# Two graph layers in split fp32: the value's bias leaves the value and joins the context, as bias times row sum

### What is the reference?

```python
# layers 0 and 1
u = einsum('bid,bjd->bij', h, h) / temper
a = softmax(u, axis=-1)
delta = a * adjacency_matrix
attn = delta / (sum(delta, axis=-1, keepdims=True) + 1e-10)
hl = h @ wl.T + b_l
hs = h @ ws.T + b_s
hr = h @ wr.T + b_r
ctx = einsum(attn * upper, hl) + diag_a[..., None] * hs + einsum(attn * lower, hr)
o = (ctx - mean) / sqrt(var + LN_EPS) * g + beta        # then relu
...
# layers 2 and 3
u = u_left * adj_tri + u_left * diag_mask + u_right * swapaxes(adj_tri, 1, 2)
delta_exp_u = exp(u) * adj
attention = delta_exp_u / (sum(delta_exp_u, axis=2, keepdims=True) + 1e-10)
h_lin = einsum('bsh,oh->bso', h, W_lin[l]) + b_lin[l]
ctx = matmul(attention, h_lin)
h = relu(_layer_norm(ctx, ln_a[l], ln_b[l]))            # std with ddof=1, eps 1e-3
```

### Which lines change?

The values are split straight from their bank: ScalarE copies the high part, VectorE subtracts it from the bank for the low part, and only then is the bank free. `biased` and GpSimd's part in it are gone. The columns beside the values now hold 1, 0 for the left side and 0, 1 for the right, so a soft context carries two row sums, in both soft layers; VectorE adds to the context, tile by tile, the left bias times the left sum and the right bias times the right sum. Layer 1 then takes its denominator in the same way as layer 0, and loses its accumulated sum and reciprocals. In the explicit layers VectorE forms the undivided context plus bias times row sum, ScalarE's division is gone, and the denominator enters at the norm's epsilon.

```diff
-GAIN_AT, SUM_AT = (0, 1, 1, 2), (3, 4, 5, 5)
+GAIN_AT, SUM_AT = (0, 1, 1, 2), (4, 5, 5, 5)
...
-        empties = {"T": relu_done, "U": exp_done, "M": mlo_done, "V": biased_done, "HS": hs_done,
+        empties = {"T": relu_done, "U": exp_done, "M": mlo_done, "V": vlo_done, "HS": hs_done,
...
-                        width = DX if l in PLAIN else D
                         if i == 0 and (b, l) == (0, 0):
                             pe.wait_ge(ones_done.sem, ones_done.at(it, 0))
-                        split_product(dst[:, 0:width], [(athi[:, a, cols], atlo[:, a, cols], vhi[:, v, 0:width], vlo[:, v, 0:width])
+                        split_product(dst[:, 0:DX], [(athi[:, a, cols], atlo[:, a, cols], vhi[:, v, :], vlo[:, v, :])
                                                         for a, v in pairs], parts_ready if i == 0 else None).then_inc(full["C"].sem, 1)
...
             def value_hi(b, l, i, it):
                 dst = vhi[:, i, 0:D] if l in SOFT else linhi[:, i, 0:D]
-                act.wait_ge(biased_done.sem, biased_done.at(it, (b, l, i)))
-                act.activation(dst, biased[:, biased_done.index[(b, l, i)] % RING, :], ACT.Copy).then_inc(vhi_done.sem, 1)
+                act.wait_ge(full["V"].sem, full["V"].at(it, (b, l, i)))
+                act.activation(dst, source_of("V", b, l, i)[:, 0:D], ACT.Copy).then_inc(vhi_done.sem, 1)
...
-                    if not soft:
-                        for t in range(NT):
-                            act.wait_ge(rrec_done.sem, rrec_done.at(it, (b, l, t)))
-                            act.activation(n[:, t, :], source_of("C", b, l, t)[:, 0:D], ACT.Copy,
-                                           scale=vecs["rec"][:, b, l, t:t + 1]).then_inc(ectx_done.sem, 1)
...
-            def add_bias(b, l, i, it):
-
-                slot = i // NT if l in SOFT else 2
-                dve.wait_ge(full["V"].sem, full["V"].at(it, (b, l, i)))
-                if i % NT == 0:
-                    dve.wait_ge(bias_in[slot].sem, bias_in[slot].at(w_turn(it, l), l))
-
-                dve.wait_ge(vhi_done.sem, vhi_done.at(it, (b, l, i), RING))
-                dve.wait_ge(vlo_done.sem, vlo_done.at(it, (b, l, i), RING))
-                dve.tensor_tensor(biased[:, biased_done.index[(b, l, i)] % RING, :], source_of("V", b, l, i)[:, 0:D],
-                                  bias[:, slot, :], ALU.add).then_inc(biased_done.sem, 1)
+            def value_lo(b, l, i, it):
+                hi, dst = (vhi[:, i, 0:D], vlo[:, i, 0:D]) if l in SOFT else (linhi[:, i, 0:D], linlo[:, i, 0:D])
+                dve.wait_ge(vhi_done.sem, vhi_done.at(it, (b, l, i)))
+                dve.tensor_tensor(dst, source_of("V", b, l, i)[:, 0:D], hi.bitcast(F32), ALU.subtract).then_inc(vlo_done.sem, 1)
...
-                        add_bias(b, l, i, it)
+                        value_lo(b, l, i, it)
                         if i == 0 and (b, l) == (0, 0):
-                            dve.memset(vhi[:, :, D:DX].bitcast(F32), 1.0)
+
+                            for side in range(2):
+                                rows = slice(side * NT, (side + 1) * NT)
+                                dve.memset(vhi[:, rows, D + side:D + side + 1].bitcast(F32), 1.0)
+                                dve.memset(vhi[:, rows, D + 1 - side:D + 2 - side].bitcast(F32), 0.0)
                             dve.memset(vlo[:, :, D:DX].bitcast(F32), 0.0).then_inc(ones_done.sem, 1)
-                        if i < NT and l in PLAIN:
+                        if i < NT:
                             dve.wait_ge(exp_done.sem, exp_done.at(it, (b, l, i)))
-                            dve.tensor_tensor(e[:, i, :], e[:, i, :], adjt[b][:, i, :], ALU.mult).then_inc(masked_done.sem, 1)
-                        elif i < NT:
-
-                            dve.wait_ge(exp_done.sem, exp_done.at(it, (b, l, i)))
-                            dve.tensor_tensor_reduce(e[:, i, :], e[:, i, :], adjs[b][:, i, :], 1.0, 0.0, ALU.mult, ALU.add,
-                                                     v["dsum"][:, i:i + 1]).then_inc(masked_done.sem, 1)
+                            dve.tensor_tensor(e[:, i, :], e[:, i, :], (adjt if l in PLAIN else adjs)[b][:, i, :],
+                                              ALU.mult).then_inc(masked_done.sem, 1)
...
-                    if l in PLAIN:
-                        dve.wait_ge(diag_done.sem, diag_done.at(it, (b, l, NT - 1)))
-                    dve.scalar_tensor_tensor(out=v["den"], in0=v["esum"], scalar=ATT_EPS, in1=v["diag" if l in PLAIN else "dsum"],
+                    dve.wait_ge(diag_done.sem, diag_done.at(it, (b, l, NT - 1)))
+                    dve.scalar_tensor_tensor(out=v["den"], in0=v["esum"], scalar=ATT_EPS, in1=v["diag"],
                                              op0=ALU.mult, op1=ALU.add).then_inc(den_done.sem, 1)
-                if s == "H" and l in MAXED:
-                    dve.wait_ge(den_done.sem, den_done.at(it, (b, l, 0)))
-                    dve.reciprocal(v["rec"], v["den"]).then_inc(rec_done.sem, 1)
-                    dve.wait_ge(rec_done.sem, rec_done.at(it, (b, l, 0)))
-                    dve.tensor_tensor(v["rec2"], v["rec"], v["rec"], ALU.mult).then_inc(rec2_done.sem, 1)
                 if s == "H" and not soft:
...
+                        for w in range(2):
+                            dve.wait_ge(bias_in[w].sem, bias_in[w].at(w_turn(it, l), l))
+                    else:
+                        dve.wait_ge(bias_in[2].sem, bias_in[2].at(w_turn(it, l), l))
                     for t in range(NT):
                         dve.wait_ge(full["C"].sem, full["C"].at(it, (b, l, t)))
-                        if l in PLAIN:
-                            dve.tensor_tensor(v["rec"][:, t:t + 1], source_of("C", b, l, t)[:, D:D + 1], v["den"][:, t:t + 1],
-                                              ALU.add).then_inc(row_den_done.sem, 1)
+                        c = source_of("C", b, l, t)
+
                         if soft:
-
+                            dve.tensor_tensor(v["rec"][:, t:t + 1], c[:, D:D + 1], v["den"][:, t:t + 1], ALU.add).then_inc(left_den_done.sem, 1)
+                            dve.tensor_copy(sums[:, t, :], c[:, D:DX]).then_inc(sums_done.sem, 1)
+                            dve.wait_ge(left_den_done.sem, left_den_done.at(it, (b, l, t)))
+                            dve.tensor_tensor(v["rec"][:, t:t + 1], c[:, D + 1:DX], v["rec"][:, t:t + 1], ALU.add).then_inc(row_den_done.sem, 1)
                             dve.scalar_tensor_tensor(out=n[:, t, :], in0=hs[:, t, :], scalar=v["diag"][:, t:t + 1],
-                                                     in1=source_of("C", b, l, t)[:, 0:D], op0=ALU.mult, op1=ALU.add).then_inc(ctx_done.sem, 1)
+                                                     in1=c[:, 0:D], op0=ALU.mult, op1=ALU.add).then_inc(ctx_done.sem, 1)
+                            dve.wait_ge(sums_done.sem, sums_done.at(it, (b, l, t)))
                             dve.wait_ge(ctx_done.sem, ctx_done.at(it, (b, l, t)))
+                            dve.scalar_tensor_tensor(out=n[:, t, :], in0=bias[:, 0, :], scalar=sums[:, t, 0:1], in1=n[:, t, :],
+                                                     op0=ALU.mult, op1=ALU.add).then_inc(left_bias_done.sem, 1)
+                            dve.wait_ge(left_bias_done.sem, left_bias_done.at(it, (b, l, t)))
+                            dve.scalar_tensor_tensor(out=n[:, t, :], in0=bias[:, 1, :], scalar=sums[:, t, 1:2], in1=n[:, t, :],
+                                                     op0=ALU.mult, op1=ALU.add).then_inc(right_bias_done.sem, 1)
+                            dve.wait_ge(right_bias_done.sem, right_bias_done.at(it, (b, l, t)))
                         else:
-                            dve.tensor_scalar(v["den"][:, t:t + 1], source_of("C", b, l, t)[:, D:D + 1], ATT_EPS, None,
-                                              ALU.add).then_inc(rsum_done.sem, 1)
-                            dve.wait_ge(rsum_done.sem, rsum_done.at(it, (b, l, t)))
-                            dve.reciprocal(v["rec"][:, t:t + 1], v["den"][:, t:t + 1]).then_inc(rrec_done.sem, 1)
-                            dve.wait_ge(ectx_done.sem, ectx_done.at(it, (b, l, t)))
+                            dve.tensor_copy(sums[:, t, 0:1], c[:, D:D + 1]).then_inc(sums_done.sem, 1)
+                            dve.tensor_scalar(v["den"][:, t:t + 1], c[:, D:D + 1], ATT_EPS, EXP_EPS,
+                                              ALU.add, ALU.mult).then_inc(rsum_done.sem, 1)
+                            dve.wait_ge(sums_done.sem, sums_done.at(it, (b, l, t)))
+                            dve.scalar_tensor_tensor(out=n[:, t, :], in0=bias[:, 2, :], scalar=sums[:, t, 0:1], in1=c[:, 0:D],
+                                                     op0=ALU.mult, op1=ALU.add).then_inc(ctx_done.sem, 1)
+                            dve.wait_ge(ctx_done.sem, ctx_done.at(it, (b, l, t)))
                         dve.bn_stats(stats[:, t, :], n[:, t, :]).then_inc(stats_done.sem, 1)
```

(112 more changed lines are left out.)

### What did one profiled run look like?

How to read it: one execution, slowest core, us unless ns; L and a number is a source line. 1 busy time by engine, 2 the same in 40 slices (tenths; PEclk the granted TensorE clock), 3 DMA queues, 4 the chain that set the end, 5 groups by cost and what they waited for, 6 DMA issues and landing times.

```text
span 2658.2 us, 43782 instructions
## 1 busy us (share of the span) xinstructions
PE 2537.8 (95%) x14496; PEld 2406.6 (91%) x14496; DVE 1890.8 (71%) x4356; ACT 1175.0 (44%) x2116; POOL 1494.8 (56%) x1485
## 2 busy tenths in 40 slices
PE   6999999999999999999999999999999999999997
PEld 6999989999899898998989989898999989989896
DVE  5776677767677676785777856778577775787766
ACT  3444444344444444345444444444444344543443
POOL 4555555655556555565555655556555564555555
PEclk9999999999999999999999999999999999999999
DMA  4101221012211112110121101211112111120111
GB/s 156 36 16 48 71 86 37 22 44 69 87 36 36 45 55 85 37 60 27 57 78 37 60 30 53 78 36 60 30 54 78 37 60 30 53 86 27 36 30 33
DMA packets 88537, 139.57 MB, mean 53 GB/s; under 512 B 4848, under 2 KB 71920, under 8 KB 88304
## 3 DMA queue, kind: packets, MB, share of 16 engines
q1 hardware_dynamic: 88304, 136.60, 16.2%
HBM read 124.00 MB, written 12.58 MB: 51 GB/s over the span
## 4 chain that ended last, share of the span: by engine, by line
PE 53%; POOL 15%; issue 14%; DVE 13%; ACT 4%; DVEq 0%; POOLq 0%; ACTq 0%
PE bank L481 50%; POOL vlo L1078 4%; PE bank L523 2%; POOL hs L1090 2%; POOL wlo L1073 2%; DVE xstats L797 2%; DVE diag_scratch L821 2%; POOL linlo L1078 1%; DVE biased L778 1%; DVE hs L842 1%; DVE x L848 1%; POOL xroot L1083 1%; POOL hTlo L1106 1%; ACT n L647 1%; DVE rs L1036 1%
## 5 line engine op out<-in xcount | busy, mean ns | idle before, releaser
L481 PE MATMUL bank<-whi,hThi 128*128 128x384 f32 x1536 | 522.8, 340 | 15.6 <-issue 11.5
L481 PE MATMUL bank<-wlo,hThi 128*128 128x384 f32 x1536 | 517.4, 337 | 0.0
L481 PE MATMUL bank<-whi,hTlo 128*128 128x384 f32 x1536 | 517.1, 337 | 0.0
L1078 POOL TENSOR_TENSOR vlo<-biased,vhi 128x384 fp32r<-128x384 f32 x256 | 275.0, 1079 | 177.4 <-ACT vhi L634 177.2
L1106 POOL TENSOR_TENSOR hTlo<-hTf,hThi 128x512 fp32r<-128x512 f32 x192 | 251.5, 1319 | 215.8 <-DVE hThi L863 215.8
L481 PEld LDWEIGHTS bank<-whi,hThi 128*128 128x128 f32 x1536 | 288.5, 188 | 23.8 <-issue 14.1
L481 PEld LDWEIGHTS bank<-wlo,hThi 128*128 128x128 f32 x1536 | 288.8, 188 | 1.3
L481 PEld LDWEIGHTS bank<-whi,hTlo 128*128 128x128 f32 x1536 | 288.4, 188 | 0.0
L1073 POOL TENSOR_TENSOR wlo<-wraw,whi 128x1152 fp32r<-128x1152 f32 x99 | 264.1, 2682 | 7.9 <-ACT whi L629 7.9
L634 ACT ACTIVATE vhi<-biased 128x384 fp32r<-128x384 f32 x256 | 134.8, 527 | 279.9 <-DVE biased L778 278.9
L778 DVE TENSOR_TENSOR biased<-bank,bias 128x384 f32<-128x384 f32 x384 | 210.3, 548 | 59.7 <-PE bank L481 58.1
(11 more groups left out here) (135 smaller groups left out, 6441.9 us busy)
## 6 DMA issues: line engine op xcount, KB each, us to landing
adjT<-in_adj_t_dram SPq DMA_DIRECT2D x16, 1024.0 KB, 5.9
adj<-in_adj_dram SPq DMA_DIRECT2D x16, 1024.0 KB, 8.0
xin<-in_x_dram SPq DMA_DIRECT2D x32, 384.0 KB, 3.4
out_dram<-x SPq DMA_DIRECT2D x32, 384.0 KB, 2.5
wraw<-in_L_gnn_Wl_dram SPq DMA_DIRECT2D x17, 576.0 KB, 4.0
wraw<-in_L_gnn_Wr_dram SPq DMA_DIRECT2D x17, 576.0 KB, 4.5
wraw<-in_L_gnn_Ws_dram SPq DMA_DIRECT2D x17, 576.0 KB, 5.0
wraw<-in_L_gnn_W_left_dram SPq DMA_DIRECT2D x16, 576.0 KB, 5.1
```

Source lines behind the costliest of these rows:

```text
L481: ins = pe.matmul(dst, a, c, start=(k == 0), stop=(k == total - 1))
L1078: pool.tensor_tensor(dst, biased[:, biased_done.index[(b, l, i)] % RING, :], hi.bitcast(F32), ALU.subtract).then_inc(vlo_done.sem, 1)
```

### How long did it take before?

| | |
|---|---|
| time, median of 3 | 2659.5 us (2659.16 to 2665.31) |
| profiled execution, its own time | 2659.97 us |
| its span | 2658.2 us |
| mean granted clock of TensorE | 0.985 |
| TensorE busy (PE) | 2537.8 us, 95% |
| VectorE busy (DVE) | 1890.8 us, 71% |
| ScalarE busy (ACT) | 1175.0 us, 44% |
| GpSimd busy (POOL) | 1494.8 us, 56% |
| bias add, L778, VectorE | x384, 210.3 us, 548 ns each |
| high part of a value of the soft layers, L634, ScalarE | x256, 527 ns each |
| low part of a value of the soft layers, L1078, GpSimd | x256, 1079 ns each |
| soft context `n`, L1003, VectorE | x128, 607 ns each |
| `x` from three tiles in SBUF, L848, VectorE | x64, 788 ns each |

### Faster or slower?

New time over old: 1.0206, so slower.

The changed kernel takes 2715.6 us (median of 4 runs, 2714.76 to 2717.79) against 2660.0 us for the kernel before beside it: ratio 1.0206, 95% interval 1.0188 to 1.0224. It is slower by 56 us, and the forecast was 2619 us, 41 us faster.

What follows compares the result with a forecast made beforehand. TensorE was taken to bound the kernel, with about 120 us idle to earn. From 2659.5 us, less 25 (soft layers), 13 (explicit layers) and 8 (clock), plus 5 for added work: about 2619 us, range 2590 to 2650.

Steps and rivals of the forecast that it cites:

- 5 us for all added work: Soft layers: VectorE's tail growing 1.5 to 2 us and its first low part waiting behind ScalarE's exponentials, together charged 5 us.
- TensorE bounds the kernel, only its idle time can be earned.: Whole kernel: TensorE busy 2537.8 of 2658.2 us, so at most about 120 us of idle time to gain.
- The values' shorter way and the freed GpSimd win about 46 us.: Over the loop: 25 us in soft layers, 13 us in explicit layers and 8 us of clock, 46 us saved.
- The term of 13 us for the explicit layers' low parts: Explicit layers: nearly all of TensorE's 15.6 us wait for the values' low parts should go, entered as 13 us.
- The price of a bias product, 0.60 us.: Soft layers' context stage: two more bias products per tile, about 0.60 us each, within 1.5 us added per tile.
- The longer tail falls in time in which TensorE works on the other graph.: Soft layers' context stage: VectorE's tail grows by 1.5 to 2 us while TensorE works on the other graph.
- The clock gives back 8 us.: First graph's layer 0: TensorE's clock, granted at 0.92 and 0.91 around the idle time, gives back some 8 us.
- The strongest other way, 2678 us.: VectorE, about 80% busy, falls behind; 32 soft stages each cost TensorE 2 us, 64 against 46 saved; slower given 0.12.

### Why was the prediction wrong?

The main cause of the loss is the pair of bias products that the change adds per context tile of the soft layers. Without them, all else as changed, the kernel took 2587.4 us, 3.0% under the kernel before; with them it is 2.1% over. They thus cost 5.1% of the time, about 135 us, where the forecast charged 5 us for all added work: that charge is the step that failed. (The percentages are to the kernel before, run beside each: 2660.0 us beside the changed kernel, 2667.0 us beside the experiments.)

The 135 us come in two halves. With the context kept in PSUM through the first two products, so that none of the three runs on SBUF alone, the same work took 2654.4 us, 0.4% under the kernel before. Some 67 us are therefore hold-up beside GpSimd; VectorE's two groups of bias products were 62 us shorter in sum there. The other 68 us or so are what the products cost without hold-up, 158 us of VectorE's work in all. Without hold-up the kernel would have come out inside the forecast range, but by luck: the rest of the change earned 80 us instead of 46, and the products cost 68 us instead of 5.

- **TensorE bounds the kernel, only its idle time can be earned.** Right as far as it went. The time lost was stands (idle time of TensorE) too, 120.4 us in the trace before and 164.9 us after, and 10 us more busy time at the granted clock around them: 0.77 in the 10 us stretch after the turn and 0.76 in the one with the 5.70 us stand, against 1.00 in undisturbed stretches (1.00 is 2.4 GHz, and what lies between is a stretch partly at 1.2 GHz).
- **The values' shorter way and the freed GpSimd win about 46 us.** The mechanism was right in the soft layers and the size too small: 3.0%, 80 us, for all of the change but the bias products. The stands in the first graph's layer 0, 4.55 us in the pair read, went. The term of 13 us for the explicit layers' low parts did not hold: of 15.6 us of waiting 9.5 us were left, and without the bias products it was 18.2 us. VectorE's low part of the attention fell from 1132 to 698 ns in the mean, its diagonal sum from 585 to 286 ns, once GpSimd had no low parts of the values to write; no run had this relief alone. Without the bias products the wait for the next layer norm (1.5 us per pair) went too, which I had not counted. The Trainium skill, "SBUF — State Buffer", section "Who interferes with whom", says that a VectorE instruction with two SBUF inputs contends with a GpSimd instruction that reads SBUF; these falls agree with it.
- **The price of a bias product, 0.60 us.** This is the first half of the failed charge, 67 us. I took it from the old context product, which has one input in PSUM, and from the first graph's stage, beside which GpSimd splits no weights. There it held: in the changed kernel a tile of the first graph takes 2.7 us and its products 0.62 us (the very first 0.98 us, beside GpSimd's low part of h). But in the second graph's stage GpSimd splits the next layer's weights (5.96 us for two of the three), and there two of the products, whose inputs all lie in SBUF, took 2.92 and 1.56 us. I had charged VectorE's old operations with this contention and credited their relief, and had not charged the new ones. The same section of the Trainium skill says that an instruction with at most one SBUF input (outside the two-port modes) does not contend; with the context in the bank the two products took 623 and 615 ns in the mean instead of 818 and 906, which agrees.
- **The longer tail falls in time in which TensorE works on the other graph.** Wrong for the second graph, and this is the second half of the failed charge, 68 us (no run parts them by graph). Behind its context comes the next layer of the first graph, on VectorE, ScalarE and GpSimd as much as on TensorE: the row maxima, the norm, gain and residual, the low parts of M, and the third weight's split, which GpSimd does only after the norm's root. All stand in order behind the tail. The stage grew by 6.1 us (3.6 us hold-up, the rest length), and TensorE then stood 5.70 us before the scores of layer 2, 2.68 us in layer 1 and 1.03 us for the weight. With hold-up gone the first of these was 2.11 us; with the products gone as well it was none.
- **The clock gives back 8 us.** It gave back nothing, as new stands took the place of the old: mean 0.976 against 0.985. Without the bias products it was 0.990, and TensorE's busy time 2515.7 us against 2537.8 us before: there the term was about 22 us, not 8 (an estimate, as these two traces were not taken beside each other).
- **The strongest other way, 2678 us.** It had each soft stage lose 2 us of TensorE because VectorE falls behind. Its direction came out, and its stages for the second graph; its mechanism only in part: VectorE does not fall behind by its share of busy time (74%, and I had guessed 80%) but by where the new work stands.
- **Not in the sum at all: the bias loads.** The longer life of the biases moves their loads to 3 us ahead of the loop's turn, and TensorE stands there 3.85 us in the mean of five turns, before 1.87. With these loads moved behind the turn the stand was 1.50 to 1.73 us. That is about 10 us of the loss. Some 7 us of it remain in the kernels without the bias products and with the context in the bank (stands of 3.14 to 3.63 us), so the 80 us above are net of them.

What stays open: how the 80 us divide between the shorter way of the values, the freed GpSimd and the explicit layers' shorter context, since no run had one of them alone (the change also puts the first tile's residual sum one step later); why the explicit layers' low parts are waited for as before; and what well-placed bias loads would give as a time, since the one place tried made the self values wait.

### What carries over to other kernels?

Price a new VectorE operation by where its inputs lie and by what GpSimd does in that very stage, not by the nearest operation of the same shape: one tensor in PSUM kept 0.62 us where SBUF alone became up to 2.92 us. When work is moved from the start of a chain to its tail, look at what is queued behind the tail on the same engine for the next piece of work, for that is what the bounding engine will wait for. When a tile lives longer, look where its reload now lands.

### What did the runs show of the hardware?

- The hold-up is near whole, not a share. The bias product of 2.92 us ran from 1184.99 to 1187.91 us beside two weight splits of 5.96 us together, and even a product over 4 elements per partition (`off`) took 2.61 us beside the third split, from 1199.46 to 1202.07 us, against 0.16 us when GpSimd was idle. With one tensor input in PSUM the same products took 0.61 and 0.62 us beside such splits. The Trainium skill, "SBUF — State Buffer", section "SBUF: two separate sides", calls this an exclusive lock and not a split of bandwidth; the durations agree.
- The loads show at the loop's turn: with three loads of 192 KB issued 3 to 4 us ahead, TensorE starts after 4.18 us instead of 1.76 and ScalarE after 2.31 instead of 0.73, but VectorE after 3.26 against 3.52 us. In the ten microseconds from 1022 us the queue of the loads took 18.7% of the 16 DMA engines' time and the two instruction queues 1.5% each. The Trainium skill, "Runtime: NRT & Kernel Launch", section "Instruction fetch mechanics", says that a taken branch to a page outside the window of two forces a fetch by DMA before execution goes on; that the fetch waits behind the loads is inferred from the two stands, not seen.
